# An LSTM's low halves in other pieces: low h of group 1 in two operations, low x in eight, and a scale chain without its bound

### Which function is being tuned?

```python
def step(carry, xw_t):                    # N=16 sequences, T=512 steps, D=H=512
    prev_h, prev_c = carry
    a = xw_t + prev_h @ Wh                # xw_t = x[:, t] @ Wx + b
    i = sigmoid(a[:, :H]); f = sigmoid(a[:, H:2*H])
    o = sigmoid(a[:, 2*H:3*H]); g = tanh(a[:, 3*H:])
    next_c = f * prev_c + i * g
    next_h = o * tanh(next_c)
    return (next_h, next_c), next_h
out = x + scan(step)                      # all float32
```

### Which lines change?

Low h of group 1 (feature blocks 2 and 3) is made in two operations of one block each, with a semaphore count after each, and TensorE waits for block 2 and block 3 separately. From the second chunk on, the low half of x is made pair of steps by pair of steps, in eight operations of half the size at positions 12, 13, 14, 15, 0, 5, 6 and 9, where there were four at 12 to 15. The bound of the x scale (`max` with TINY) is replaced by a constant fifth column of `x_tops`, and the chain that took positions 6 to 10 now takes 6 to 8.

```diff
+LATE_PAIRS = {0: 4, 5: 5, 6: 6, 9: 7}
-        x_tops = sb("x_tops", [128, 4], F32)
+        x_tops = sb("x_tops", [128, QUARTERS + 1], F32)
...
-                    pe.wait_ge(h_ready, NG * t + 1)
+                    pe.wait_ge(h_ready, 3 * t + 1)
                     recurrent_high(par, 0, (0, 1))
                     pe.wait_ge(h_high_ready, NG * t + 2)
                     recurrent_low(par, 0, (2, 3))
-                    pe.wait_ge(h_ready, NG * t + 2)
-                    recurrent_high(par, 0, (2, 3)).then_inc(acc_ready, 1)
+                    pe.wait_ge(h_ready, 3 * t + 2)
+                    recurrent_high(par, 0, (2,))
+                    pe.wait_ge(h_ready, 3 * t + 3)
+                    recurrent_high(par, 0, (3,)).then_inc(acc_ready, 1)
...
-                            pe.wait_ge(x_ready, QUARTERS * (chunk + 1) + 1)
+                            pe.wait_ge(x_ready, QUARTERS + CHUNK // 2 * chunk + 1)
...
+            dve.memset(x_tops[:, QUARTERS:], TINY / 128).then_inc(x_tops_done, 1)
...
+            def low_of_x_pair(chunk, pair):
+                halves = x_halves[:, pair]
+                dve.wait_ge(x_high_ready, QUARTERS * chunk + pair // 2 + 1)
+                dve.scalar_tensor_tensor(halves[:, :, 1, :], x_ring[chunk % 2][:, pair, :].rearrange("p (c b) -> p c b", b=2 * B),
+                                         scales[chunk % 2][:, 0:1], halves[:, :, 0, :], ALU.mult, ALU.subtract).then_inc(x_ready, 1)
...
-                low_of_h(1)
+                low_of_h(2, 1, 2)
+                low_of_h(3, 1, 2)
                 dve.wait_ge(cell_kept, NG * (t + 1))
...
+                if chunk > 0 and at in LATE_PAIRS:
+                    low_of_x_pair(chunk, LATE_PAIRS[at])
...
                 elif at == 6:
-                    x_bound_of()
+                    x_exponent_of(x_sums)
                 elif at == 7:
-                    dve.wait_ge(scale_step, 5 * chunk + 6)
-                    x_exponent_of()
-                    dve.wait_ge(scale_step, 5 * chunk + 7)
+                    dve.wait_ge(scale_step, 4 * chunk + 6)
                     x_scale_of()
+                    dve.wait_ge(scale_step, 4 * chunk + 7)
+                    acc_scale_of()
                 elif at == 8:
-                    dve.wait_ge(scale_step, 5 * chunk + 8)
-                    acc_scale_of()
-                elif at == 9:
-                    dve.wait_ge(scale_step, 5 * chunk + 9)
+                    dve.wait_ge(scale_step, 4 * chunk + 8)
                     scales_of(later)
-                elif at == 10:
-                    dve.wait_ge(scale_step, 5 * chunk + 10)
+                    dve.wait_ge(scale_step, 4 * chunk + 9)
                     inverses_of(later)
                 elif at in (12, 13, 14, 15):
-                    low_of_x(chunk + 1, at - 12)
+                    low_of_x_pair(chunk + 1, at - 12)
```

More of the change, by code:

```diff
@@ L393, in _ @@
             pe.wait_ge(acc_filled, 1)
-            pe.wait_ge(h_ready, NG)
+            pe.wait_ge(h_ready, 3)
             for c in range(C):
@@ L491, in x_bound_of, with x_exponent_of @@
                 dve.tensor_scalar(x_bound[:], x_sums, TINY, None, ALU.max).then_inc(scale_step, 1)
-            def x_exponent_of():
-                dve.tensor_scalar(x_exponent[:], x_bound[:].bitcast(I32), 0x7F800000, None, ALU.bitwise_and).then_inc(scale_step, 1)
+            def x_exponent_of(top):
+                dve.tensor_scalar(x_exponent[:], top.bitcast(I32), 0x7F800000, None, ALU.bitwise_and).then_inc(scale_step, 1)
             def x_scale_of():
@@ L513, in _ @@
             dve.wait_ge(scale_step, 1)
-            x_exponent_of()
+            x_exponent_of(x_bound[:])
+            dve.memset(x_tops[:, QUARTERS:], TINY / 128).then_inc(x_tops_done, 1)
             dve.wait_ge(scale_step, 2)
@@ L537, in _ @@
             dve.scalar_tensor_tensor(h_halves[1][:, :, 2, :], h0_feat[:], scales[0][:, 2:3], h_halves[1][:, :, 1, :],
-                                     ALU.mult, ALU.subtract).then_inc(h_ready, NG)
+                                     ALU.mult, ALU.subtract).then_inc(h_ready, 3)
             def low_of_x(chunk, q):
@@ L593, in full_h, with low_of_h @@
                     dve.tensor_tensor(h_feat[par][:, 2 * n:2 * n + 2, :], og, ct, ALU.mult).then_inc(h_feat_ready, 1)
-                def low_of_h(n):
-                    cs = slice(2 * n, 2 * n + 2)
-                    dve.wait_ge(h_feat_ready, nth[n])
+                def low_of_h(first, blocks, kept):
+                    cs = slice(first, first + blocks)
+                    dve.wait_ge(h_feat_ready, NG * t + kept)
                     dve.tensor_tensor(h_halves[par][:, cs, 2, :], h_feat[par][:, cs, :], h_halves[par][:, cs, 1, :], ALU.subtract)\
@@ L614, in _ @@
                 keep_cell(0)
-                low_of_h(0)
+                low_of_h(0, 2, 1)
                 high_of_h(1)
@@ L639, in _ @@
                 elif at == 5:
-                    dve.wait_ge(x_tops_done, QUARTERS * (chunk + 1))
+                    dve.wait_ge(x_tops_done, QUARTERS * (chunk + 1) + 1)
                     dve.tensor_reduce(x_top[:], x_tops[:], AX.X, ALU.max).then_inc(x_top_ready, 1)
                 elif at == 6:
-                    x_bound_of()
+                    x_exponent_of(x_sums)
                 elif at == 7:
-                    dve.wait_ge(scale_step, 5 * chunk + 6)
-                    x_exponent_of()
-                    dve.wait_ge(scale_step, 5 * chunk + 7)
+                    dve.wait_ge(scale_step, 4 * chunk + 6)
                     x_scale_of()
+                    dve.wait_ge(scale_step, 4 * chunk + 7)
+                    acc_scale_of()
                 elif at == 8:
-                    dve.wait_ge(scale_step, 5 * chunk + 8)
-                    acc_scale_of()
-                elif at == 9:
-                    dve.wait_ge(scale_step, 5 * chunk + 9)
+                    dve.wait_ge(scale_step, 4 * chunk + 8)
                     scales_of(later)
-                elif at == 10:
-                    dve.wait_ge(scale_step, 5 * chunk + 10)
+                    dve.wait_ge(scale_step, 4 * chunk + 9)
                     inverses_of(later)
                 elif at in (12, 13, 14, 15):
-                    low_of_x(chunk + 1, at - 12)
+                    low_of_x_pair(chunk + 1, at - 12)
 def kernel(**inputs):
```

### What did one profiled run look like?

How to read it: one execution, slowest core, us unless ns; L and a number is a source line. 1 busy time by engine, 2 the same in 40 slices (tenths; PEclk the granted TensorE clock), 3 DMA queues, 4 the chain that set the end, 5 groups by cost and what they waited for, 6 DMA issues and landing times.

```text
span 1852.5 us, 106126 instructions
## 1 busy us (share of the span) xinstructions
PE 1689.1 (91%) x45152; PEld 1075.3 (58%) x45152; DVE 1706.9 (92%) x9734; ACT 1014.0 (55%) x3991; POOL 546.6 (30%) x1563
## 2 busy tenths in 40 slices
PE   4899999999999999999999999999999999999997
PEld 2555555555555555555555555555555555555555
DVE  7999999999999999999999999999999999999998
ACT  5555555555555555555555555555555555555554
POOL 1233222233322223322223322223322223322322
PEclk9999999999999999999999999999999999999999
DMA  5000000000000000000000000000000000000000
GB/s 211 15 27 21 21 26 21 21 23 24 21 21 26 21 21 26 21 21 21 27 21 21 26 21 21 22 25 21 21 26 21 21 23 24 21 21 27 18 12 15
DMA packets 39069, 49.05 MB, mean 26 GB/s; under 512 B 4416, under 2 KB 36160, under 8 KB 38592
## 3 DMA queue, kind: packets, MB, share of 16 engines
q1 hardware_dynamic: 37152, 37.77, 6.5%
q10 hardware_dynamic: 1440, 4.49, 0.6%
HBM read 25.46 MB, written 16.78 MB: 23 GB/s over the span
## 4 chain that ended last, share of the span: by engine, by line
DVE 69%; PE 20%; ACT 8%; issue 3%; DMA 1%; ACTq 0%; DVEq 0%
DVE turned L561 22%; DVE mailbox L565 13%; PE acc L372 12%; DVE products L574 11%; ACT gates L298 7%; PE acc L378 7%; DVE h_halves L589 4%; DVE h_halves L598 3%; DVE gates L583 3%; DVE x_halves L544 3%; DVE out_ring L626 3%; DVE h_feat L593 3%; DVE x_tops L637 2%; DVE mailbox L579 2%; DMA wx<-in_wx 1%
## 5 line engine op out<-in xcount | busy, mean ns | idle before, releaser
L372 PE MATMUL acc<-wh_low,h_halves 128*32 128x256 f16 x16384 | 720.2, 274 | 137.3 <-DVE h_halves L589 131.9
L378 PE MATMUL acc<-wh_high,h_halves 128*32 128x256 f16 x16384 | 722.7, 275 | 0.0
L364 PE MATMUL x_accs<-wx_high,x_halves 128*32 128x512 f16 x8192 | 620.4, 379 | 2.5 <-DVE x_halves L544 1.4
L372 PEld LDWEIGHTS acc<-wh_low,h_halves 128*32 128x32 f16 x16384 | 391.1, 96 | 397.8 <-DVE h_halves L589 382.3
L298 ACT ACTIVATE gates<-mailbox 128x96 f32<-128x96 f32 x1024 | 256.1, 250 | 635.8 <-DVE mailbox L565 635.8
L561 DVE STREAM_TRANSPOSE turned<-acc 128x256 f32<-128x256 f32 x1024 | 458.6, 448 | 58.3 <-PE acc L378 52.6
L215 POOL TENSOR_SCALAR o_gate<-gates,scales 128x32 f32<-128x32 f32 x1024 | 374.1, 365 | 418.3 <-ACT gates L303 418.3
L207 POOL TENSOR_TENSOR o_preact<-turned 128x32 f32<-128x32 f32 x512 | 163.4, 319 | 869.7 <-DVE turned L561 869.7
L378 PEld LDWEIGHTS acc<-wh_high,h_halves 128*32 128x32 f16 x16384 | 344.3, 96 | 114.8
L364 PE MATMUL x_accs<-wx_low,x_halves 128*32 128x512 f16 x4096 | 398.9, 379 | 0.0
L243 ACT ACTIVATE acc<-x_accs,step_mask 128x512 f32<-128x512 f32 x512 | 334.8, 654 | 0.0
(11 more groups left out here) (79 smaller groups left out, 723.4 us busy)
## 6 DMA issues: line engine op xcount, KB each, us to landing
out<-out_ring SPq DMA_DIRECT2D x128, 128.0 KB, 2.1
x_ring<-in_x SPq DMA_DIRECT2D x120, 128.0 KB, 3.0
wx<-in_wx ACTq DMA_DIRECT2D x4, 512.0 KB, 8.2
wx<-in_wx SPq DMA_DIRECT2D x4, 512.0 KB, 8.2
wh<-in_wh SPq DMA_DIRECT2D x4, 512.0 KB, 16.8
wh<-in_wh ACTq DMA_DIRECT2D x4, 512.0 KB, 17.2
x_ring<-in_x SPq DMA_DIRECT2D x2, 512.0 KB, 16.6
b_rows<-in_b ACTq DMA_DIRECT2D x1, 256.0 KB, 21.3
```

What stands on the lines that cost most here:

```text
L364: last = pe.matmul(x_acc[pair % 2][32 * j:32 * j + 32], x_halves[:, pair % (CHUNK // 2), c, half], w[:, c].rearrange("p (n q) g -> p q n g ...
L372: pe.matmul(acc[par][32 * j:32 * j + 32, n, 0:GL], h_halves[1 - par][:, c, 0:2], w_low["wh"][:, c, n * Q + j], start=False, stop=False, sk ...
L378: last = pe.matmul(acc[par][32 * j:32 * j + 32, n, 0:GL], h_halves[1 - par][:, c, 1:3], w_high["wh"][:, c, n * Q + j], start=False, stop=c ...
```

### How long did it take before?

| what | value |
|---|---|
| median of 3 runs | 1853.45 us (1853.22 to 1853.56) |
| the profiled execution, its own time | 1854.27 us |
| its span | 1852.5 us |
| DVE busy | 1706.9 us, 92% of the span |
| PE busy | 1689.1 us, 91% |
| ACT busy | 1014.0 us, 55% |
| POOL busy | 546.6 us, 30% |
| chain that ended last, by engine | DVE 69%, PE 20%, ACT 8%, issue 3% |
| granted TensorE clock | 0.999 of full speed |

### What was expected?

One recurrence was taken as the bound: VectorE makes h, TensorE works until group 0 is complete, VectorE transposes. Overflow of +6 us less 2 us of gain gave about +4, so 1857 us, 8 in 10 between 1849 and 1862.

### What happened to the run time?

New time over old: 0.9987, so close to no change.

The changed kernel takes 1850.46 us (median of 22 runs, 1849.77 to 1851.73) against 1852.99 us of the kernel before in the same jobs (22 runs, 1851.68 to 1854.48): ratio 0.9987, 95% interval 0.9982 to 0.9993. That is 2.5 us or 0.13% faster. It is a small change, but the interval leaves out 1, and the slowest of the new runs (1851.73) is hardly above the fastest of the old (1851.68).

What follows compares the result with a forecast made beforehand.

Steps and rivals of the forecast that it cites:

- nearly balanced: TensorE's path against VectorE's tail: steps without a tail and with low x both 3.52 us; 0.40 us before the transpose.
- the added operation: One more VectorE operation in every step, estimated at 0.08 us from start to start, hidden where there is room.
- Low h released earlier: One-block operation before the matmuls at 935.67, perhaps 0.015 us shorter; brings them forward by 0.01 us at most.
- some 250 steps whose tail leaves room: Steps where the earlier matmuls were credited as gain: 1 to 3 us in total.
- halving low x: Positions 12 to 15: gives nothing beyond room that TensorE's path hides.
- the searches: Positions 1 to 4: 0.33 us plus 0.08 for the extra operation leaves about 0.01 over.
- The overflow of the tails: VectorE work beyond the room before the transpose: 0.2 us a chunk, 6 us over 31 chunks, all on the path.
- Position 5: Tail with a half low x (0.27 us, estimated) and the last search: some 0.04 us over.
- position 6: Tail said to be the same as at 5, with the exponent: some 0.04 us over.
- 7 0.07: Tail at position 7 gets two dependent operations, one of 0.27 us: 0.07 us over.
- 8 0.03: Tail at position 8 gets two more operations: 0.03 us over.
- The other side that was named: Low h ends last every step, 0.02 us earlier counts, extra operation 0.05: about 1848 us; faster by over 0.2%: 0.25.

### Why was the prediction wrong: the gain was there in every step, and the tails overflowed less?

The forecast was 1857 us, 4 us slower; the measured time is 1850.46 us, 2.5 us faster than the 1852.99 beside it. The main cause is the split of low h of group 1. With low h of group 1 back in one operation and everything else of the change kept, the kernel took 1853.74 us against 1853.15 of the kernel before, timed again beside it: no gain. With the split alone, low x whole and the scale chain as before, the steps with room were 8 ns shorter, but the four steps with low x were 60 to 67 ns longer and the time was 1859.06 us. So the halved low x and the shorter scale chain bring no time by themselves (ratio 1.0004, interval 0.9995 to 1.0013), and are together worth 8.6 us (1859.06 less 1850.46) once the split is there. By the lengths of the steps that is the halved low x: against the kernel with the split alone, positions 12 to 15 are 292 ns a chunk shorter, 9.1 us over 31 chunks, and the other positions together 28 ns longer. That the split costs time alone, the pieces of x gain none alone, and the two together gain is the point of this case.

**The mechanism.** Between the release of low h and the end of group 0, TensorE does two groups of four matmuls, one for block 2 and one for block 3. Each group has its weight loads, and the lead is the time from the start of a group's first load to the start of its first matmul. At position 11 the loads before the change stood just ahead of matmuls that start at 935.67:

```profile
935.66 0.34 PEld L378 LDWEIGHTS acc<-wh_high,h_halves 128*32 128x32 f16 x16
```

After it they start at 933.62 and the matmuls at 933.64. At position 10 (the last row is the changed kernel with TensorE made to wait for both blocks ahead of block 2), in ns, as means over chunks 1 to 30 of each trace:

```
                        lead of      matmuls of block 2    load of block 2 to     step
                        block 2      to those of block 3   matmuls of block 3
before                     7.6            114.2                121.8              3516.2
split of h taken out       6.0            115.4                121.4              3515.6
split of h alone          23.6            109.3                132.9              3508.2
changed kernel            24.2            109.2                133.4              3507.0
wait for both blocks       1.6            119.5                121.1              3583.1
```

Before the change the matmuls of block 2 started no later than TensorE's own rounds let them (109 ns behind the group before), and that did not change: from the first matmul on high h of group 0 to that on block 2 it is 901 ns before and after. But their weight loads had waited for the semaphore and came only 8 ns ahead, and the group behind them then started 114 ns later, not 109. A one-block operation releases the loads 18 ns sooner behind the start of low h (226.5 against 245.0 ns), the lead grows to 24 ns, and the next group follows at 109. The third column says where the bound lies: wherever the lead is short, the matmuls of block 3 start 121 to 122 ns behind the load of block 2, and otherwise 109 ns behind its matmuls. So a lead of some 12 ns would do here (an estimate, 121 less 109), and the rest is to spare.

Of the 9.2 ns of this step, 5.0 lie in this spacing. Another 5.4 lie ahead of it, between the transpose and the first matmul on high h of group 0 (2161 ns against 2167), and 1.0 is lost behind it. That earlier stretch is 2 to 5 ns shorter than before in all the other kernels, the one with low h in one operation included (2165 ns), and what shortens it is not explained.

The Trainium skill, "TensorE: Matmul & The Clock Gate", section "Architectural detail: the array is 16× 32×32, not 1× 128×128", says that TensorE's queue can pull a weight load ahead of matmuls in flight. Read with that rule, a load held by a semaphore loses its lead, and the trace agrees: loads that wait for nothing stand 107 ns or more ahead of their matmuls here, those of block 2 stood 8 ns ahead before the change and 24 after.

**Step by step.**

- The two engines were said to be nearly balanced, with 0.40 us for VectorE between the output operation and the transpose. Right: the whole low x needed 0.39 and became the limit as soon as the 0.07 us of the added operation came on top.
- Low h released earlier was said to bring the matmuls of block 2 forward by at most 0.01 us. The size of the gain in a step was right (8 to 10 ns), but not for the reason given: in TensorE's order those matmuls did not move, 5 to 6 ns came from the ones behind them and the rest from an earlier stretch. That the size was met is in part luck.
- This gain was credited only to some 250 steps whose tail leaves room, 2 us in all, and halving low x was said to give nothing at 12 to 15. This is the step that failed most. A step of 3506 ns, 10 less than before, was reached at positions 12 to 15 too, where a half low x now leaves room, and nearly at the searches 2, 3 and 4 (3505 to 3508). Held against 3506 ns for every step, the gain without overflows is 56267 (a chunk before) - 16 x 3506 = 171 ns a chunk, 5.3 us over 31 chunks.
- The overflow of the tails was put at 0.2 us a chunk, 6 us. It measured 56172 (a chunk after) - 16 x 3506 = 76 ns a chunk, 2.4 us. The added operation was put at 0.08 us from start to start and costs 0.068 (the output operation starts 178 ns behind low h, where it was 109). Position 5 was put 0.04 over and is 0.003, position 6 0.04 and is 0.007, 7 0.07 and is 0.045, 8 0.03 and is 0.016. At 5, 6 and 8 the last small operation of the tail costs only 0.07 to 0.08 from its start to the transpose; at 7 the last one costs 0.19. The searches were put at 0.04 together and cost 0.009, at position 1.
- With the measured terms the sum is -5.3 + 2.4 = -2.9 us by the step lengths of the two traces; the timed medians differ by 2.5. The forecast had -2 + 6, so the gain was put at less than half and the cost at more than twice what they measured, and the sign came out wrong.
- The other side that was named, that the release of low h counts in every step and the added operation costs less, has the right sign. Its conditions held in part: the earlier release counts in every step whose tail fits, but the operation cost 0.068 us and not 0.05, and eight tails did not stay within the room. Its 1848 us put the gain twice too high.

That the separate release matters, and not the smaller operations, is shown by the changed kernel with TensorE made to wait for both blocks first: 1887.62 us in one run, with 77 ns more in nearly every step. Against the changed kernel the loads of block 2 then come some 88 ns later behind the start of low h, its matmuls start 66 ns later, and the spacing behind them is 10 ns longer.

The Trainium skill, "VectorE: DVE Perf Modes", section "⚠️ The TRN2 errata — SBUF-src ops pay a fixed extra latency per instruction", has a fit for a float32 addition of two tensors, (N + 151) / 0.96 ns, which it compares with measurements at 512 and 2048 elements. Carried down to the 32 and 16 elements a partition of this subtraction with f16 output, it gives 191 and 174 ns, an estimate; the traces have 191 for the old operation and 174 for the first of the two new ones. So 17 of the 18 ns of the earlier release could have been worked out.

### What carries over to other kernels?

Where a semaphore holds a weight load, look at how far the load stands ahead of its matmul, and not only at whether the matmul itself is late: here 17 to 18 ns more lead took 5 to 6 ns off the group behind it, step after step. Releasing the first block of a result by itself buys such a lead, and costs an operation on the engine that makes it; where that engine's tail is as long as the other engine's path, the tail has to be cut first or in the same change. When two engines are balanced to some 10 ns, sum the tail position by position, and credit a shorter path to every position whose tail still fits.

### What did the runs show of the hardware that was not expected?

- A group of four matmuls of 256 columns on four strips follows the one before after 109 ns if that one's loads came 19 to 25 ns ahead, after 114 to 116 at 6 to 8 ns, and after 119 to 120 at 1 to 2 ns. For leads of 1 to 9 ns, from the start of the held load to the start of the next group it is 121 to 122 ns in all six traces.
- A transpose of 128x256 that TensorE's semaphore started took about 450 ns. One that TensorE had already released, and that waited only for the VectorE operation before it, took 439 to 443 ns, and what follows in its step came some 7 to 11 ns sooner (the next operation at 473 to 478 ns instead of 484). So a tail that overflows by 9 ns or less costs it once, and the steps that follow give it back: this is how position 1 is 3515 ns and positions 2 to 4 are 3505 to 3508 although their tails leave no room.
